# Adding the causal mask on VectorE instead of multiplying it in on TensorE, in the attention of a gated attention and expert layer

## The chip, the core and the metric

The kernel runs on one core of a Trainium2 chip. A core has five engines, each with its own stream of instructions: TensorE (PE in the rows, with its weight loads as PEld), VectorE (DVE), ScalarE (ACT), GpSimd (POOL) and SyncE (SP), which only issues transfers here. They wait for one another by counting semaphores. TensorE writes to PSUM; VectorE and ScalarE read from it. The metric is the time of one execution on the device, in microseconds (us).

## The reference

The input x has 4 sequences of 1024 tokens and 512 columns. What is computed, cut to what matters:

```python
xn = layernorm(x)
# attention: 16 heads of 128, 4 key/value heads
q = rope_and_scale(xn @ Wq); k = rope_and_scale(xn @ Wk); v = xn @ Wv
scores = einsum('bhqd,bhkd->bhqk', q, k) / sqrt(128)
scores = where(tril, scores, -inf)            # causal
s = softmax(scores) @ v, all heads side by side, @ Wo
# experts: 8 of them, the best 2 for each token, by their router weights
g = silu(experts(xn))
out = x + s * g
```

The causal mask concerns only the 128 x 128 block on the diagonal of each query tile: blocks to its right are never computed, blocks to its left are allowed in full.

## The kernel before, in words

`build` runs three stages one after the other: `stage_route` (normalisation, router), `stage_experts` (the expert matrices, until about 2542 us) and `stage_attention`, to which the change belongs. Every matrix product is made of three, from operands split into a high and a low part: high x high, high x low, low x high.

The attention works in rounds. A round `it` is one sequence and one key/value head with its 4 query heads, so there are 16. A round has eight steps `i`, 0 to 7, one for each tile of 128 queries. Tile `i` sees keys 0 to 128(i+1), so the scores of a head are 128 x 128(i+1). Three tiles are in flight at a time. In step `i` TensorE

- turns the probabilities of tile i-1 (`turn`, L1203, into `a_ppt`) and multiplies them with v (`use`, L1215, into `a_po`), key tile by key tile,
- projects q, k and v of tile i+1 (`q_part` L1139, `kv` L1154),
- makes the scores of heads 2 and 3 of tile i (`scores`, L1189, into `a_ps`),
- multiplies the output of tile i-2 with Wo (`wo_part`, L1232, into `a_pm`),
- and at the end turns the rotated q and k of tile i+1 (`turn_qk`, L1165 and L1170) and makes the scores of its heads 0 and 1.

`slot_plan` deals these pieces out into slots between the key tiles, by costs that are numbers in the program; all engines follow the same plan. The order on each engine is therefore written out. The scores of head h lie in `a_ps0` or `a_ps1` (h modulo 2), and TensorE writes the scores of head h+2 there once ScalarE has read those of head h.

The mask is a fourth matmul behind the three of the last chunk of columns (L1192): the identity times a matrix that holds 0 and -1e30. Both are rounded copies, `a_ident_r` and `a_mask_r`, made by ScalarE at the stage's start (L1291, L1293). The last matmul of a head raises `scored`.

Behind it: VectorE takes the maximum of each row, negated (`maximum`, L1418, into `a_nmax`); ScalarE takes the exponential with it and the row's sum (L1312, into `a_prob`); VectorE inverts the sums of two heads (L1423, `a_recip`); GpSimd multiplies (L1056). ScalarE copies the turned probabilities from PSUM (L1322, `a_pth`), and VectorE makes the low part (L1430, `a_ptl`), for which `use` waits. For q and k the same pair is L1307 and L1440 (`a_qth`, `a_qtl`, `a_kth`, `a_ktl`); the scores of head 0 wait for `a_ktl`. VectorE's rotation of q and k is L1394 and L1398 (`a_rc`, `a_rs`), GpSimd adds the two (L1063, L1066, `a_qk`). Wo is split in step 2 (L1342, L1459) and the projections' weights in step 6 (L1335, L1454).

The last head group of each sequence finishes the output too: in 32 of the 128 steps GpSimd gathers the expert outputs of 128 tokens in two goes, VectorE mixes them (L1465, L1467), ScalarE takes the silu (L1346), VectorE multiplies and adds (L1475, L1478). VectorE does the mix ahead of `a_qtl`, the rest behind the second maximum of the step; the next gather waits for it. These are called mix steps below, the others ordinary steps. A step is counted here from one last mask matmul of head 1 to the next.

## Time and profile before

| what | value |
|---|---|
| time, median of 3 runs | 5063.06 us (5058.57 to 5067.95) |
| profiled execution, its own time | 5062.74 us |
| its span, first to last instruction | 5060.9 us |
| mean granted TensorE clock, as a share of full speed | 0.948 |
| TensorE busy, attention's ordinary stretches (2700 to 3000 us) | 286.38 of 300 us |
| TensorE busy, a stretch with mix steps (3000 to 3300 us) | 241.79 of 300 us |
| VectorE busy in the same two | 184.39 and 169.55 us |

A row of the timeline gives the start, the duration, the engine, the line, the operation, what it writes and reads, and in brackets how long the engine had idled and whose signal ended that. Durations of matmuls hold the time until the result is there, so they overlap: what a matmul costs a full engine is the distance from its start to the next one's. An engine's share of busy time says little by itself: which engine's work ends a step differs from step to step.

### The profile page before, as it was taken

The numbers are of one execution on the slowest core, as the hardware profiler recorded it, in microseconds if no ns is written. First come the engines' busy times: TensorE is split into PE (matmuls) and PEld (weight loads), VectorE is DVE, ScalarE is ACT, GpSimd is POOL, SyncE is SP. The second block draws the span as 40 slices with busy tenths as digits, with TensorE's granted clock in tenths as the row PEclk, the third lists the DMA queues.
The fourth block names the chain that finished last, engine by engine and source line by source line (L and its number), as shares of the span: only waits on it lengthen the run. The fifth ranks groups of instructions, "written<-read, shape, count | busy, mean of one in ns | idle before, by whom it ended". The sixth has DMA issues, their size and how long they took to land. (4 is left out here: it accounts for less than half of the span.)

```text
span 5060.9 us, 68819 instructions
## 1 busy us (share of the span) xinstructions
PE 4455.4 (88%) x23493; PEld 3903.1 (77%) x23494; DVE 2153.0 (43%) x3749; ACT 1723.4 (34%) x3406; POOL 1131.5 (22%) x1599
## 2 busy tenths in 40 slices
PE   6408999999999999999979997899978999789985
PEld 6407888888888888888868886688767887678874
DVE  3203222222222222222246665566655565566654
ACT  1003222222222222222234444444444444444442
POOL 0140000000000000000023334333343333433333
PEclk9759999999999999999989998999989999899997
DMA  5503222222222221222130013200132001310013
GB/s 194 176 12 116 77 77 77 77 77 77 77 77 77 77 65 51 77 77 77 57 86 22 22 36 88 53 22 22 39 90 57 14 22 51 90 44 22 13 40 69
DMA packets 234047, 325.20 MB, mean 64 GB/s; under 512 B 16522, under 2 KB 130874, under 8 KB 233850
## 3 DMA queue, kind: packets, MB, share of 16 engines
q1 hardware_dynamic: 187226, 218.11, 13.6%
q0 software_dynamic: 27184, 69.00, 5.8%
q10 hardware_dynamic: 19440, 35.40, 1.8%
q8 instruction: 132, 2.16, 0.2%
q14 instruction: 65, 0.53, 0.0%
HBM read 240.25 MB, written 82.19 MB: 64 GB/s over the span
## 5 line engine op out<-in xcount | busy, mean ns | idle before, releaser
L602 PE MATMUL e_up<-e_up_hi,e_xth 128*128 128x448 f32 x2144 | 795.9, 371 | 12.1 <-DVE e_xtl L725 12.0
L602 PE MATMUL e_up<-e_up_hi,e_xtl 128*128 128x448 f32 x2144 | 783.7, 366 | 0.0
L602 PE MATMUL e_up<-e_up_lo,e_xth 128*128 128x448 f32 x2144 | 783.2, 365 | 0.0
L1056 POOL TENSOR_SCALAR a_prob<-a_prob,a_recip 128x896 f32<-128x896 f32 (+7 forms) x512 | 395.5, 784 | 1026.4 <-DVE a_recip L1423 1025.5
L731 DVE TENSOR_TENSOR e_htl<-e_ht,e_hth 128x512 fp32r<-128x512 f32 (+1 forms) x270 | 155.7, 618 | 916.0 <-ACT e_hth L670 916.0
L1430 DVE TENSOR_TENSOR a_ptl<-a_ppt,a_pth 128x512 fp32r<-128x512 f32 x576 | 386.5, 686 | 351.8 <-ACT a_pth L1322 347.1
L1322 ACT ACTIVATE a_pth<-a_ppt 128x512 fp32r<-128x512 f32 x576 | 332.8, 596 | 567.7 <-PE a_ppt L1203 567.4
L1312 ACT ACTIVATE a_prob<-a_ps,a_nmax 128x896 f32<-128x896 f32 (+7 forms) x512 | 378.9, 741 | 326.9 <-DVE a_nmax L1418 326.8
L572 POOL DMA_INDIRECT e_xg<-xn_rows,e_idx x135 | 139.3, 1032 | 1561.0 <-PE e_px L593 1544.8
L1189 PE MATMUL a_ps<-a_kth,a_qth 128*128 128x512 f32 (+3 forms) x768 | 297.4, 387 | 195.0 <-DVE a_ktl L1440 195.0
L602 PEld LDWEIGHTS e_up<-e_up_hi,e_xth 128*128 128x128 f32 x2144 | 403.9, 188 | 45.9 <-issue 12.5
L602 PEld LDWEIGHTS e_up<-e_up_lo,e_xth 128*128 128x128 f32 x2144 | 404.3, 189 | 31.6
L602 PEld LDWEIGHTS e_up<-e_up_hi,e_xtl 128*128 128x128 f32 x2144 | 403.5, 188 | 31.5
L1418 DVE TENSOR_REDUCE a_nmax<-a_ps 128x1 f32<-128x896 f32 (+7 forms) x512 | 375.8, 750 | 77.6 <-PE a_ps L1192 71.8
L619 PE MATMUL e_py<-e_down_hi,e_hth 128*128 128x512 f32 x945 | 381.4, 404 | 7.6 <-DVE e_htl L731 7.2
L1203 PE MATMUL a_ppt<-a_ident,a_prob 128*128 128x128 f32 x2304 | 345.0, 283 | 32.2 <-issue 26.2
L619 PE MATMUL e_py<-e_down_lo,e_hth 128*128 128x512 f32 x945 | 370.4, 392 | 0.0
L619 PE MATMUL e_py<-e_down_hi,e_htl 128*128 128x512 f32 x945 | 370.4, 392 | 0.0
L1203 PEld LDWEIGHTS a_ppt<-a_ident,a_prob 128*128 128x128 f32 x2304 | 284.0, 146 | 82.3 <-issue 29.0
L1189 PEld LDWEIGHTS a_ps<-a_kth,a_qth 128*128 128x128 f32 x768 | 155.1, 202 | 233.6 <-issue 184.8
L745 DVE TENSOR_TENSOR e_h<-e_up,e_gate 128x448 f32<-128x448 f32 x268 | 165.7, 618 | 345.1 <-ACT e_gate L693 345.1
L1189 PE MATMUL a_ps<-a_ktl,a_qth 128*128 128x512 f32 (+3 forms) x768 | 280.5, 365 | 0.0
(197 smaller groups left out, 8949.1 us busy)
## 6 DMA issues: line engine op xcount, KB each, us to landing
e_ring<-in_L_ffn_w SPq DMA_DIRECT2D x204, 448.0 KB, 4.0
expert_out<-e_yo ACTq DMA_DIRECT2D x135, 256.0 KB, 2.0
a_raw<-in_L_attn_Wq SPq DMA_DIRECT2D x16, 1024.0 KB, 5.2
a_raw<-in_L_attn_Wo SPq DMA_DIRECT2D x16, 1024.0 KB, 5.2
expert_out<-r_zrow SPq DMA_DIRECT2D x2, 6144.0 KB, 33.6
r_xin<-in_L_attn_x SPq DMA_DIRECT2D x8, 1024.0 KB, 9.4
xn_rows<-r_xn SPq DMA_DIRECT2D x8, 1024.0 KB, 6.9
xt_hi<-r_xth SPq DMA_DIRECT2D x8, 1024.0 KB, 4.1
```

The costliest lines, as they stand in the source:

```text
L572: nc.gpsimd.indirect_dma_start(xg[:, :], None, sc.xn, bass.IndirectOffsetOnAxis(idx[:, 0:1], 0)).then_inc(gathered, 16)
L602: last = nc.tensor.matmul(p_up[c][w][:, 0:HN], xs[:, d, :], ws[buf][:, w, d, c * HN:(c + 1) * HN], start=(n == 0), stop=(n == 3 * DC - 1))
L619: last = nc.tensor.matmul(p_y[:, :], hs[:, m, :], ws[buf][:, m, :], start=(n == 0), stop=(n == 3 * MC - 1))
L731: nc.vector.tensor_tensor(htl[:, a:b, :], p_ht[i][:, 0:(b - a) * P].rearrange("p (m t) -> p m t", t=P), hth[:, a:b, :].bitcast(F32), ALU.s ...
L745: nc.vector.tensor_tensor(h[:, c * HN:(c + 1) * HN], p_up[c][1][:, 0:HN], gate[:, c * HN:(c + 1) * HN], ALU.mult).then_inc(h_ready, 1)
L1056: nc.gpsimd.tensor_scalar(a, a, recip[i % 2][:, h:h + 1], 1.0, ALU.mult, ALU.mult).then_inc(normed, 1)
L1189: last = nc.tensor.matmul(dst[:, a:b], q[:, h, :], k[:, a:b], start=(n == 0), stop=(n == 2 and not diagonal))
L1203: last = nc.tensor.transpose(p_pt[r % 2][:, h * P:(h + 1) * P], prob[i % 2][:, h, k * P:(k + 1) * P], ident[:, :])
L1312: nc.scalar.activation(prob[i % 2][:, h, 0:n], p_s[h % 2][:, 0:n], ACT.Exp, bias=nmax[i % 2][:, h:h + 1], accum_out=total[i % 2][:, h:h + ...
L1322: nc.scalar.activation(pth[n % 2][:, :], p_pt[r % 2][:, :], ACT.Copy).then_inc(p_hi, 1)
L1418: nc.vector.tensor_reduce(nmax[i % 2][:, h:h + 1], p_s[h % 2][:, 0:(i + 1) * P], AX_X, ALU.max, negate=True).then_inc(maxed, 1)
L1430: nc.vector.tensor_tensor(ptl[n % 2][:, :], p_pt[r % 2][:, :], pth[n % 2][:, :].bitcast(F32), ALU.subtract).then_inc(p_lo, 1)
```

## The change

The mask matmul and its two rounded operands go. VectorE adds the mask, unrounded, to the diagonal columns of the scores in PSUM, waits for that by a semaphore of its own, `masked`, and then takes the maximum over all columns as before. `scored` is now raised by the last of the score matmuls themselves. VectorE waits once for the mask at the start of the stage; TensorE's and ScalarE's waits for the copies go.

```diff
-        ident_r = sb("a_ident_r", [P, P], F32R)
         mask = sb("a_mask", [P, P])
-        mask_r = sb("a_mask_r", [P, P], F32R)
...
                 for a in range(0, width, 512):
                     b = min(a + 512, width)
-                    diagonal = b == width
-                    parts = ((qth, kth), (qth, ktl), (qtl, kth))
-                    for n, (q, k) in enumerate(parts):
-                        last = nc.tensor.matmul(dst[:, a:b], q[:, h, :], k[:, a:b],
-                                                start=(n == 0), stop=(n == 2 and not diagonal))
-                    if diagonal:
-                        last = nc.tensor.matmul(dst[:, b - P:b], ident_r[:, :], mask_r[:, :], start=False, stop=True)
+                    for n, (q, k) in enumerate(((qth, kth), (qth, ktl), (qtl, kth))):
+                        last = nc.tensor.matmul(dst[:, a:b], q[:, h, :], k[:, a:b], start=(n == 0), stop=(n == 2))
                 last.then_inc(scored, 1)
...
             pe.wait_ge(ident_done, 2)
-            pe.wait_ge(ident_split, 1)
-            pe.wait_ge(mask_split, 1)
...
         def _(act):
-            act.wait_ge(ident_done, 2)
-            nc.scalar.activation(ident_r[:, :], ident[:, :], ACT.Copy).then_inc(ident_split, 1)
-            act.wait_ge(mask_done, 2)
-            nc.scalar.activation(mask_r[:, :], mask[:, :], ACT.Copy).then_inc(mask_split, 1)
...
             def maximum(it, i, h):
                 dve.wait_ge(scored, 4 * count(it, i) + h + 1)
+                d = p_s[h % 2][:, i * P:(i + 1) * P]
+                nc.vector.tensor_tensor(d, d, mask[:, :], ALU.add).then_inc(masked, 1)
+                dve.wait_ge(masked, 4 * count(it, i) + h + 1)
                 nc.vector.tensor_reduce(nmax[i % 2][:, h:h + 1], p_s[h % 2][:, 0:(i + 1) * P], AX_X, ALU.max,
                                         negate=True).then_inc(maxed, 1)
...
             dve.wait_ge(acc_zero, 1)
+            dve.wait_ge(mask_done, 2)
```

TensorE before, at the end of step 7 and the start of the next step 0: v times the probabilities, scores of heads 0 and 1 of tile 0, then the turning of probabilities.

```order
L1215 MATMUL a_po<-a_pth,a_vl 128x512
L1176 ISA
L1182 ISA
L1189 MATMUL a_ps<-a_kth,a_qth 128x128
L1189 MATMUL a_ps<-a_ktl,a_qth 128x128
L1189 MATMUL a_ps<-a_kth,a_qtl 128x128
L1192 MATMUL a_ps<-a_mask_r,a_ident_r 128x128
L1189 MATMUL a_ps<-a_kth,a_qth 128x128
L1189 MATMUL a_ps<-a_ktl,a_qth 128x128
L1189 MATMUL a_ps<-a_kth,a_qtl 128x128
L1192 MATMUL a_ps<-a_mask_r,a_ident_r 128x128
L1199 REGISTER_ALU
```

TensorE now, at the same place.

```order
L1207 MATMUL a_po<-a_pth,a_vl 128x512
L1173 ISA
L1179 ISA
L1184 MATMUL a_ps<-a_kth,a_qth 128x128
L1184 MATMUL a_ps<-a_ktl,a_qth 128x128
L1184 MATMUL a_ps<-a_kth,a_qtl 128x128
L1184 MATMUL a_ps<-a_kth,a_qth 128x128
L1184 MATMUL a_ps<-a_ktl,a_qth 128x128
L1184 MATMUL a_ps<-a_kth,a_qtl 128x128
L1191 REGISTER_ALU
```

Only the two mask matmuls are gone; nothing else on TensorE moved. The lines are 5 to 8 lower in the changed program.

VectorE before, in step 6: the low part of turned probabilities, a quarter of the projections' weights, the maximum of head 3, and what follows until `a_ktl`.

```order
L1430 TENSOR_TENSOR a_ptl<-a_ppt,a_pth 128x512
L1453 ISA
L1454 TENSOR_TENSOR a_wl<-a_raw,a_wh 128x768
L1417 REGISTER_ALU
L1418 TENSOR_REDUCE a_nmax<-a_ps 128x1
L1429 REGISTER_ALU
L1430 TENSOR_TENSOR a_ptl<-a_ppt,a_pth 128x512
L1453 REGISTER_ALU
L1454 TENSOR_TENSOR a_wl<-a_raw,a_wh 128x768
```

VectorE now, at the same place.

```order
L1418 TENSOR_TENSOR a_ptl<-a_ppt,a_pth 128x512
L1441 ISA
L1442 TENSOR_TENSOR a_wl<-a_raw,a_wh 128x768
L1402 REGISTER_ALU
L1404 TENSOR_TENSOR a_ps<-a_ps,a_mask 128x128
L1406 TENSOR_REDUCE a_nmax<-a_ps 128x1
L1417 REGISTER_ALU
L1418 TENSOR_TENSOR a_ptl<-a_ppt,a_pth 128x512
L1441 REGISTER_ALU
L1442 TENSOR_TENSOR a_wl<-a_raw,a_wh 128x768
```

One add stands ahead of the maximum, with no register instruction between them. It is the same at each of the 512 maxima.

## Rows read from the trace of the kernel before

**Rows 1.** The page, part 1: busy us, share, instructions, of the whole span.

```profile
PE 4455.4 (88%) x23493; PEld 3903.1 (77%) x23494; DVE 2153.0 (43%) x3749; ACT 1723.4 (34%) x3406; POOL 1131.5 (22%) x1599
```

**Rows 2.** Busy time by stretch: steps 4 and 6, a round, a mix step.

```profile
core 0: us, PE busy (x) PEld busy (x) DVE busy (x) ACT busy (x) POOL busy (x), PEclk, DMA share, GB/s
...
2899.69:2916.41 16.72, 16.72 (x99) 14.48 (x99) 10.11 (x19) 7.13 (x16) 5.59 (x8) 1.00 0.00 1
...
2934.56:2956.55 21.99, 20.24 (x112) 17.06 (x112) 15.84 (x25) 11.83 (x22) 6.45 (x8) 1.00 0.11 39
...
2835.91:2975.83 139.92, 133.05 (x758) 114.37 (x758) 86.43 (x156) 62.29 (x141) 44.34 (x64) 0.99 0.06 20
3068.73:3095.00 26.27, 20.89 (x106) 17.68 (x105) 14.01 (x24) 10.74 (x21) 11.57 (x14) 0.84 0.34 80
```

**Rows 3.** Waits from 2570 us on: us in total, times, longest.

```profile
PE a_ps L1189 <- DVE a_ktl L1440: 194.3, 42, 8.5
```

**Rows 4.** Groups by form, 2400 to 5060 us: busy us, mean ns, idle before.

```profile
L1192 PE MATMUL a_ps<-a_mask_r,a_ident_r 128*128 128x128 f32 x512 | 125.1, 244 | 0.0
```

**Rows 5.** Timeline, TensorE, end of step 6: start us, us, what.

```profile
2955.04 0.22 PE L1192 MATMUL a_ps<-a_mask_r,a_ident_r 128*128 128x128 f32 x1
2955.10 0.45 PE L1189 MATMUL a_ps<-a_kth,a_qth 128*128 128x512 f32 x1
2955.39 0.40 PE L1189 MATMUL a_ps<-a_ktl,a_qth 128*128 128x512 f32 x1
2955.62 0.40 PE L1189 MATMUL a_ps<-a_kth,a_qtl 128*128 128x512 f32 x1
```

**Rows 6.** Timeline, TensorE, in a mix step, at the lower clock.

```profile
3066.59 0.31 PE L1192 MATMUL a_ps<-a_mask_r,a_ident_r 128*128 128x128 f32 x1
3066.70 0.73 PE L1189 MATMUL a_ps<-a_kth,a_qth 128*128 128x512 f32 x1
```

**Rows 7.** Timeline, VectorE: rotation of k, and the mix, whose second waits.

```profile
2845.12 0.29 DVE L1394 TENSOR_TENSOR a_rc<-a_ps,a_rot 128x128 f32<-128x128 f32 x1 [0.49 <-ACT a_vr L1300]
2845.32 0.28 DVE L1398 TENSOR_TENSOR a_rs<-a_ps,a_rot 128x128 f32<-128x128 f32 x1
...
3061.04 0.49 DVE L1465 TENSOR_SCALAR a_yg<-a_yg,a_wcol 128x512 f32<-128x512 f32 x1 [6.89 <-DMA a_yg<-expert_out,a_idx]
3061.56 0.75 DVE L1467 SCALAR_TENSOR_TENSOR a_yg<-a_yg,a_wcol 128x512 f32<-128x512 f32 x1
```

**Rows 8.** Timeline, all engines, start of step 0.

```profile
2836.67 0.48 DVE L1418 TENSOR_REDUCE a_nmax<-a_ps 128x1 f32<-128x128 f32 x2
...
2836.99 0.37 ACT L1312 ACTIVATE a_prob<-a_ps,a_nmax 128x128 f32<-128x128 f32 x1 [0.95 <-DVE a_nmax L1418]
...
2837.97 0.69 DVE L1430 TENSOR_TENSOR a_ptl<-a_ppt,a_pth 128x512 fp32r<-128x512 f32 x1 [0.82 <-ACT a_pth L1322]
...
2838.76 0.19 PEld L1215 LDWEIGHTS a_po<-a_pth,a_vh 128*128 128x128 f32 x1
```

**Rows 9.** Timeline, GpSimd and TensorE's weight loads, step 1.

```profile
2860.03 1.29 POOL L1063 TENSOR_TENSOR a_qk<-a_rc,a_rs 128x512 f32<-128x512 f32 x1
...
2861.37 0.43 PEld L1165 LDWEIGHTS a_ppt<-a_ident,a_qk 128*128 128x128 f32 x4 [0.20 <-POOL a_qk L1063]
```

**Rows 10.** Timeline, ScalarE and TensorE, step 2.

```profile
2868.27 2.21 ACT L1342 ACTIVATE a_woh<-a_raw 128x512 fp32r<-128x512 f32 x4
...
2873.34 0.50 PE L1232 MATMUL a_pm<-a_woh,a_oth 128*128 128x512 f32 x1 [1.55 <-DVE a_rs L1398]
```

**Rows 11.** Timeline, VectorE and TensorE's weight loads, start of step 5.

```profile
2918.19 0.69 DVE L1430 TENSOR_TENSOR a_ptl<-a_ppt,a_pth 128x512 fp32r<-128x512 f32 x1 [0.56 <-ACT a_pth L1322]
...
2919.21 0.19 PEld L1215 LDWEIGHTS a_po<-a_pth,a_vh 128*128 128x128 f32 x1
```

**Rows 12.** Timeline, ScalarE and TensorE, end of step 6.

```profile
2948.01 1.01 ACT L1312 ACTIVATE a_prob<-a_ps,a_nmax 128x896 f32<-128x896 f32 x1 [0.28 <-DVE a_nmax L1418]
...
2953.56 0.49 PE L1189 MATMUL a_ps<-a_kth,a_qth 128*128 128x512 f32 x1 [1.75 <-DVE a_ktl L1440]
```

**Rows 13.** Timeline, VectorE, end of step 0 of a mix round.

```profile
3175.13 0.68 DVE L1445 TENSOR_TENSOR a_otl<-a_po,a_oth 128x512 fp32r<-128x512 f32 x1
3175.74 0.41 DVE L1418 TENSOR_REDUCE a_nmax<-a_ps 128x1 f32<-128x256 f32 x1
```

More of the change, by code:

```diff
@@ L887, in stage_attention @@
         p_m = bank("a_pm")
-        ident_done, ident_split, mask_done, mask_split = (
-            sem("a_ident_done"), sem("a_ident_split"), sem("a_mask_done"), sem("a_mask_split"))
+        ident_done, mask_done, masked = sem("a_ident_done"), sem("a_mask_done"), sem("a_masked")
         tables_loaded, pos_ready, acc_zero = sem("a_tables_loaded"), sem("a_pos_ready"), sem("a_acc_zero")
```

## The prediction, made before the changed kernel was run

> **What bounds the kernel now.** I read the busy shares of the page first, then the span cut into attention steps, then the waits, then the timeline round the mask.
>
> TensorE is busy for 88% of the span, VectorE for 43% [rows 1]. That is an average over stages; the change touches only the attention stage, from 2542 us on. There the program repeats a round of eight steps (query tiles 0 to 7 of one head group). Cut at the score matmuls that end each step, an ordinary round takes 139.92 us with TensorE busy for 133.05. Step 4 has no idle time at all (16.72 of 16.72), step 6 has 1.75 us of it, and a step that also mixes the expert outputs takes 26.27 us and has 5.4 [rows 2]. There are 16 rounds' worth of steps, 128 in all: 96 ordinary ones and 32 with the mix. So in most ordinary steps TensorE itself sets the time, and an instruction taken off it pays. But TensorE's largest wait, for VectorE's `a_ktl`, is 194.3 us in 42 places [rows 3], the most of them the mix steps and step 6 of each round. There the chain through VectorE sets the time, and an instruction put on it costs.
>
> **What the removed matmuls are worth.** 512 mask matmuls, 4 per step, listed with a mean of 244 ns [rows 4]. That is a latency. What counts is the distance between starts: the mask starts at 2955.04, the next matmul 0.06 later, and the one after it only 0.29 after that, where two 512-wide matmuls otherwise lie 0.23 apart [rows 5]. A mask thus takes 0.06 + 0.06 = 0.12, and I use 0.11, since the rounding of these rows allows 0.10 to 0.12. The last mask of a step is followed by transposes, whose own distance is shorter, so I give it only its 0.06. Behind a 128-wide score matmul (tiles 0 and 4) it is 0.11 again. An ordinary step therefore saves 0.40, in tiles 0 and 4 up to 0.44. At the lower granted clock, behind the long waits of mix steps, mask to next matmul is 0.11 [rows 6], twice as long.
>
> On TensorE alone the sum is 512 x 0.10 = about 52 us. It is an upper end, not the forecast.
>
> The Trainium skill, "TensorE: Matmul & The Clock Gate", section "Back-to-back issue gap", has N/2.4 + about 2.5 ns for a matmul by itself, 56 ns for the mask's 128 columns, and says that this under-counts where weights are loaded for each matmul. By the bare formula a mask would be worth 0.06; by the caveat, more, and with that the trace agrees (0.06 to the next start and as much again behind it).
>
> **What the add costs.** VectorE gets 512 adds of 128 x 128 with one operand and the result in PSUM, and the maximum waits for each. The nearest rows are the 128 x 128 multiplies from PSUM: 0.28 long, and 0.20 apart when the second doesn't wait [rows 7]. A wait of VectorE for its own previous instruction shows in the mix: 0.49 from 3061.04, the next starts at 3061.56, so 0.03 after the end [rows 7]. So the add moves the maximum by 0.28 + 0.03 = 0.31. Bounds: 0.20 if the wait costs nothing, 0.55 if the result in PSUM costs as much again as the whole instruction (no row shows VectorE writing PSUM; 0.28 + 0.28 rounded). I take 0.33, next to the lower rows, and call it d.
>
> **Where d is on the path.** VectorE is half idle, so this is a matter of order, not of throughput. Step by step, for one ordinary round (a minus is time gained):
>
> - Step 0. At the end of a step VectorE does a_otl, two maxima, then the first two a_ptl. The first maximum releases ScalarE's exponential (2836.99), behind which stand the two copies of the transposed probabilities, then VectorE's a_ptl at 2837.97, done 0.69 later, at 2838.66. TensorE's weights for the matmul that needs it load at 2838.76 [rows 8]: 0.10 to spare, and some 0.07 more before the matmul is late. The chain gets d longer, and TensorE arrives 0.22 earlier, since two masks are gone. It stalls for 0.33 + 0.22 - 0.17 = 0.38, so of 0.44 only 0.06 is left: -0.06.
> - Step 1. The same chain goes on into VectorE's reciprocal and GpSimd's queue (two normalisations, four halves of v, then the add of the rotated q, 2860.03 to 2861.32). TensorE's transposes of q wait for it at 2861.37 [rows 9]. All four masks of this tile lie ahead of that wait, so their gain vanishes in it, and d comes on top, less some 0.06 of play: +0.27.
> - Step 2. ScalarE's splitting of Wo stands behind the same exponentials (2868.27), VectorE's part behind it, then the rotation of q, and TensorE waits 1.55 for that [rows 10]. Masks lost, d added: +0.33.
> - Step 3. Slack is large. The last mask stands ahead of a short wait for the rotated k, and is lost; 0.17 + 0.11 remain: -0.28.
> - Step 4. No wait, nothing near: -0.44.
> - Step 5. a_ptl ends at 2918.88, the weights load at 2919.21 [rows 11]: 0.33 to spare. The chain loses d, and TensorE comes 0.17 earlier (one mask of 0.11, one of 0.06). Its matmul has some 0.07 of play here too. Stall 0.33 + 0.17 - 0.40 = 0.10, of 0.40 saved: -0.30.
> - Step 6. Masks 1 to 3 count (-0.28), the fourth and d don't: the exponential behind the last maximum comes 0.28 late for it already, ScalarE's splitting of the weights stands behind, VectorE's behind that, then a_ktl, for which TensorE waits 1.75 [rows 12]. So d is on the path in full: -0.28 + 0.33 = +0.05.
> - Step 7. Like step 5, but the first maximum waits for TensorE, whose signal now comes 0.06 earlier: stall 0.05, so -0.35.
>
> Sum: -0.06 + 0.27 + 0.33 - 0.28 - 0.44 - 0.30 + 0.05 - 0.35 = -0.78 a round, times 12 ordinary rounds = -9.4 us.
>
> **Mix steps.** Their length is a loop: mix, a_ktl, scores of two heads, second maximum, gate, gathers, mix. The two masks of that stretch run at the lower clock: about 0.2 for the one between the heads and 0.1 for the last, 0.3 together; the second maximum gets d. That is +0.03 for each of 29. In step 0 of three batches VectorE isn't waiting for TensorE: a_otl starts at 3175.13, the maximum directly behind at 3175.74 [rows 13], so both adds count, +0.66 each. In about ten steps the loop goes on through TensorE to the k and v projection, with one more mask ahead, -0.1 each. Together 0.9 + 2.0 - 1.0 = +2 us.
>
> **What costs nothing.** The two copies on ScalarE and the waits for them stood ahead of the first weights, for which ScalarE waited anyway; the new wait of VectorE for the mask comes when that has long been built. In the loop body, the adds for heads 2 and 3 stand behind the rotation of q, and VectorE idles ahead of its next a_ptl in every ordinary step, so d goes into idle time there, step 6 excepted.
>
> The profiled execution took 5062.74 us, the median of the runs is 5063.06, which is the same. 5062.7 - 9.4 + 2 = **5055 us**.
>
> **Rivals.**
> - The wait is free. d is then 0.20, as between the two multiplies of rows 7. d is on the path in 7 of 8 steps of 12 rounds (84, counting the small ones) and in some 34 mix steps, so each 0.1 of it is worth about 12 us. 5055 - 0.13 x 118 = 5040. For it: the pair stands 0.20 apart. Against it: that pair has no wait, and the mix's pair has one and shows the end waited for. The Trainium skill, "VectorE: DVE Perf Modes", section "The DRAIN you can't avoid", reports the same time for eight copies with and without a semaphore; by that rule this rival would hold, but the mix's rows speak for the later start.
> - TensorE alone decides: all masks count, adds nowhere: 5062.7 - 52 = 5011. Against it stand rows 8 to 12.
> - Slower: the add's write to PSUM is dear. At d = 0.55 every place above moves 0.22 further: 5055 + 0.22 x 118 = 5081. It decides from d = 0.48 on (5055 + 0.15 x 118 = 5073). From about 0.5 also VectorE's two adds in a row reach the a_ptl behind them. Nothing in the rows excludes it, and nothing suggests it.
> - A mask is worth only 0.06. The change still masks, but TensorE's stream hardly shortens: the round comes out at about +0.1, the mix steps at +7: 5071.
> - That the change doesn't do what it says: a 128-wide add can't be folded away, and TensorE's list of instructions is shorter by the masks, so I give this nothing.
>
> **How the numbers follow.** About 0.2%, 10 us, is what a measurement of this kernel can tell from no change. Forecast, 5047 to 5064: 0.60. Free wait: 0.13. TensorE alone: 0.03. Slower: 0.16. Cheap masks: 0.08. Of the forecast's 0.60, 0.19 lies below 5053; with the two rivals below that is faster 0.35. Slower is the third rival's 0.16 and 0.02 of the fourth: 0.18. The rest, 0.47, is no change that can be told. The range of eight in ten takes the free wait in and goes up to d = 0.50: 5039 to 5075.
>
> **What would show it.** In the profile after: the add listed at 0.28 (0.27 to 0.35), the maximum starting 0.03 behind its end; scores of step 6 waiting 2.1 us rather than 1.75 for a_ktl; w0 of step 2 waiting about 2.1 rather than 1.55, and step 1 with a wait of 0.7 at the transposes of q; new short waits of TensorE for a_ptl in steps 0 and 5; step 4 at 16.3 rather than 16.72; an ordinary round 139.1. If step 0 shows no stall, the play was larger than I took it and the time is lower; if mix steps grow by over 0.3 each, the loop holds more of d than I counted.

## The result, and the profile after

The changed kernel takes 5086.27 us (median of 7 runs, 5079.69 to 5091.69), the kernel before on the same chip 5064.37 (7 runs, 5058.57 to 5069.22): 1.004 times as long, 95% interval 1.0029 to 1.0052. The forecast was 5055, with a range of 5039 to 5075. The change costs 22 us where I had it gain 8.

The page of the changed kernel, part 1, answers to [rows 1]:

```profile
PE 4447.7 (87%) x22981; PEld 3865.7 (76%) x22982; DVE 2294.4 (45%) x4261; ACT 1724.9 (34%) x3404; POOL 1128.8 (22%) x1599
```

512 matmuls are gone from TensorE, 512 adds have come to VectorE, and ScalarE lost its two copies. The add itself, in the groups by form (busy us, mean ns, idle before):

```profile
L1404 DVE TENSOR_TENSOR a_ps<-a_ps,a_mask 128x128 f32<-128x128 f32 x512 | 149.1, 291 | 56.1 <-PE a_ps L1184 54.0
```

and in the timeline at the end of step 1 (compare [rows 7] and [rows 13]):

```profile
2874.26 0.29 DVE L1404 TENSOR_TENSOR a_ps<-a_ps,a_mask 128x128 f32<-128x128 f32 x1
2874.58 0.56 DVE L1406 TENSOR_REDUCE a_nmax<-a_ps 128x1 f32<-128x384 f32 x1
```

0.29 long, the maximum 0.32 after the add's start: the delay d is what I took (0.33). The waits of TensorE that I had named are there as well: at w0 in step 2, and for `a_ktl` in step 6.

```profile
2882.32 0.51 PE L1224 MATMUL a_pm<-a_woh,a_oth 128*128 128x512 f32 x1 [2.23 <-DVE a_rs L1383]
2882.66 0.40 PE L1224 MATMUL a_pm<-a_wol,a_oth 128*128 128x512 f32 x1
...
2883.44 0.63 PE L1224 MATMUL a_pm<-a_wol,a_oth 128*128 128x512 f32 x1
2883.87 0.63 PE L1224 MATMUL a_pm<-a_woh,a_otl 128*128 128x512 f32 x1
...
2962.79 0.49 PE L1184 MATMUL a_ps<-a_kth,a_qth 128*128 128x512 f32 x1 [2.20 <-DVE a_ktl L1428]
```

The wait of step 2 was 1.55 [rows 10] and is 2.23; that of step 6 was 1.75 [rows 12] and is 2.20. What I had not looked for is in the rows behind the first wait: half a microsecond later the same 512-wide matmuls last 0.63 instead of 0.40 and lie 0.43 apart instead of 0.23. The stretches show it as the granted clock (step 2, step 4, two of step 6, step 3; columns as in [rows 2]):

```profile
2873.63:2889.90 16.27, 14.04 (x68) 11.73 (x68) 11.83 (x25) 7.16 (x18) 6.14 (x8) 0.90 0.32 97
2909.36:2925.62 16.26, 16.26 (x96) 14.02 (x95) 11.21 (x23) 7.13 (x16) 5.58 (x8) 1.00 0.00 0
2801.54:2825.01 23.47, 21.26 (x109) 17.54 (x109) 17.50 (x29) 12.19 (x23) 6.46 (x8) 0.93 0.12 45
2943.41:2965.40 21.99, 19.79 (x109) 16.53 (x108) 16.87 (x29) 11.90 (x22) 6.46 (x8) 1.00 0.07 27
2889.90:2909.36 19.46, 16.24 (x81) 13.26 (x80) 10.44 (x24) 6.11 (x15) 5.13 (x8) 0.91 0.00 1
```

and the kernel before has for steps 2 and 3 of the same round:

```profile
2865.27:2879.66 14.39, 12.84 (x72) 11.05 (x72) 10.70 (x21) 7.16 (x18) 6.12 (x8) 1.00 0.38 112
2879.66:2899.69 20.03, 16.46 (x85) 13.92 (x84) 9.41 (x19) 6.33 (x15) 5.17 (x8) 0.91 0.01 2
```

Step 4 is 0.46 shorter (16.72 in [rows 2]). Step 2 is 1.88 longer, of which only 0.68 is wait: for the rest TensorE works at the lower of its two levels (1.2 instead of 2.4 GHz). Step 6 comes in two lengths, 21.99 to 22.02 and 23.11 to 23.60; the long one shown has a granted clock of 0.93, the short one 1.00.

All steps, cut as before, mean us and TensorE's idle time in brackets. "Ordinary" are 12 or 13 of a kind; the change is over all of them (the three steps 3 at a batch's end are counted in).

| step | before | after | change in all | forecast in all |
|---|---|---|---|---|
| 0 | 17.81 (0.16) | 17.84 (0.29) | +0.4 | -0.8 |
| 1 | 10.89 (0.11) | 11.13 (0.64) | +3.1 | +3.5 |
| 2 | 14.33 (1.51) | 16.07 (2.18) | +22.6 | +4.3 |
| 3 | 18.83 (2.63) | 19.06 (2.79) | +2.8 | -3.4 |
| 4 | 16.71 (0) | 16.24 (0) | -5.6 | -5.3 |
| 5 | 18.16 (0) | 17.79 (0) | -4.4 | -3.6 |
| 6 | 21.98 (1.75) | 22.80 (2.20) | +9.8 | +0.6 |
| 7 | 19.28 (0) | 19.12 (0) | -1.9 | -4.2 |
| mix steps | 756.3 in all | 750.6 in all | -5.7 | +2 |
| until the first step | 2570.2 | 2573.3 | +3.1 | 0 |

The sum of the changes is +24, the spans differ by 23.9 (5060.9 and 5084.8).

For what follows, the loops of the program matter. A loop body is one round, and it begins with step 3. An outer loop runs over three batches (sequences); in each, an inner loop goes through the body three times, and a copy of the round with the mix steps follows. A last loop of three rounds does the fourth sequence. So the program jumps back ten times: six times inside the batches, twice at a batch's end, twice in the last loop.

Step 3 seems unchanged, but its rows are not. Before, TensorE stopped there with nothing to wait for; now VectorE does, and TensorE waits for it. Before, at the start of step 3:

```profile
2879.66 0.22 PE L1192 MATMUL a_ps<-a_mask_r,a_ident_r 128*128 128x128 f32 x1
2883.06 1.96 PE L1203 MATMUL a_ppt<-a_ident,a_prob 128*128 128x128 f32 x8 [3.18 <-issue]
```

After, at the same place:

```profile
2890.14 1.04 PE L1195 MATMUL a_ppt<-a_ident,a_prob 128*128 128x128 f32 x8
...
2896.74 0.69 DVE L1418 TENSOR_TENSOR a_ptl<-a_ppt,a_pth 128x512 fp32r<-128x512 f32 x1 [4.54 <-issue]
2897.48 0.80 PE L1207 MATMUL a_po<-a_pth,a_vh 128*128 128x512 f32 x1 [2.86 <-DVE a_ptl L1418]
```

The page's part on the queues has one that carries instructions for each of the two, q8 falling and rising with TensorE's list and q14 with VectorE's (runs 7 and 8 will show ScalarE's instructions on q14 as well). Before:

```profile
q8 instruction: 132, 2.16, 0.2%
q14 instruction: 65, 0.53, 0.0%
```

After:

```profile
q8 instruction: 57, 0.93, 0.1%
q14 instruction: 98, 0.80, 0.1%
```

q8 lost 75 packets, q14 gained 33. So there were two theories to test: (1) the granted clock falls behind a wait that grew from 1.5 to 2.2 us; (2) at the loop's end one engine fetches its body again, before TensorE, after VectorE, and the two losses happen to be alike. A third stands in some of the expectations as the rival: that the adds are dear wherever they stand, by contention in PSUM.

### The profile page after: what moved, and what is told of

It reads as the page before. It is cut to its first block and busy times, and to the rows that moved or that the text cites. A ratio compares the mean times of both kernels' runs of the same rounds, so it can differ in the third digit from the quotient of the medians.

```text
span 5084.8 us, 68304 instructions
## 1 busy us (share of the span) xinstructions
PE 4447.7 (87%) x22981; PEld 3865.7 (76%) x22982; DVE 2294.4 (45%) x4261; ACT 1724.9 (34%) x3404; POOL 1128.8 (22%) x1599
## 5 line engine op out<-in xcount | busy, mean ns | idle before, releaser
L1406 DVE TENSOR_REDUCE a_nmax<-a_ps 128x1 f32<-128x896 f32 (+7 forms) x512 | 388.0, 758 | 17.5
L1184 PE MATMUL a_ps<-a_kth,a_qtl 128*128 128x512 f32 (+3 forms) x768 | 284.8, 371 | 0.0
```

Source lines behind the costliest of these rows:

```text
L1184: last = nc.tensor.matmul(dst[:, a:b], q[:, h, :], k[:, a:b], start=(n == 0), stop=(n == 2))
L1406: nc.vector.tensor_reduce(nmax[i % 2][:, h:h + 1], p_s[h % 2][:, 0:(i + 1) * P], AX_X, ALU.max, negate=True).then_inc(maxed, 1)
```

## The experiments

Ratios are to the kernel before, run on the same chip in the same series.

**1. Tile 2 back on TensorE.** The split is by a function `on_pe(i, h)`; VectorE adds where it is false.

```diff
+def on_pe(i, h):
+    return i == 2
...
-                    diagonal = b == width
+                    diagonal = b == width and on_pe(i, h)
...
+                if not on_pe(i, h):
+                    nc.vector.tensor_tensor(d, d, mask[:, :], ALU.add).then_inc(masked, 1)
+                    dve.wait_ge(masked, len(DVE_MASKS) * it + DVE_MASKS.index((i, h)) + 1)
```

> The changed kernel, but the mask of tile 2 (its four heads) is again a matmul; 28 of the 32 adds of a round stay on VectorE. Clock theory: in the changed kernel TensorE waits 2.2 us instead of 1.55 for the rotation of q in step 2, its granted clock falls behind that wait, and step 2 takes 16.27 us instead of 14.39, of which some 1.2 us are the slower clock. With tile 2 as before the wait is 1.55 to 1.6 again, the clock stays high, step 2 takes 14.4, and the kernel gets 13 x 1.87 = 24 us faster than the changed one: about 5062 us, ratio to before 1.000. Rival, the add itself is dear wherever it stands (contention in PSUM): only the wait's own growth of 0.7 us a step comes back, 9 us, 5077 us.

Measured: 5063.38 us, ratio 0.9999 (0.999 to 1.0008). Step 2 is 14.04 in every ordinary round but the first:

```profile
2867.64:2881.68 14.04, 12.48 (x71) 10.74 (x71) 10.36 (x21) 7.16 (x18) 6.13 (x8) 1.00 0.36 112
...
2875.71 0.50 PE L1240 MATMUL a_pm<-a_woh,a_oth 128*128 128x512 f32 x1 [1.56 <-DVE a_rs L1406]
```

Taking back four adds a round of 32 took away as much as the whole net loss; the rival of contention had 5077. Step 2 alone gives 27 us back. Step 6 still has its long rounds (22.98 on the mean), and step 3 its stall.

**2. The removal alone.** Neither engine masks, so the scores above the diagonal count too; all else is as in the changed kernel.

```diff
-                d = p_s[h % 2][:, i * P:(i + 1) * P]
-                nc.vector.tensor_tensor(d, d, mask[:, :], ALU.add).then_inc(masked, 1)
-                dve.wait_ge(masked, 4 * count(it, i) + h + 1)
```

> The changed kernel without the adds: nothing is masked, so the output is another one. This is the change's gain by itself. If only the order counts, an ordinary round loses 0.44, 0, 0, 0.28, 0.44, 0.40, 0.28, 0.40 us in steps 0 to 7, 2.2 together, 27 us in 12 rounds, and the mix steps about 0.3 each, 10 us: 5027 us. Clock theory: step 2's wait grows by the lost masks alone to about 1.9 us; if the clock falls there too, 15 us come back and it is 5042 us. Contention theory: 5027 us or less, since nothing is added.

Measured: 5007.85 us, 0.9889 (0.9874 to 0.9904). That is below what either theory had been given (5027 and 5042), and it is where contention had it (5027 or less). The profile shows why it says nothing for contention: step 3 is at 15.08 to 15.13 inside the batches, where both real kernels have 19.5 to 20.7, with 58 and 65 packets on the two queues. The removal takes TensorE's stall away, and no add brings VectorE's. Step 3 is 37 us shorter in all, where the expectations had 3.

**3. The add alone**, with the mask matmuls kept.

```diff
+                nc.vector.tensor_tensor(d, d, mask[:, :], ALU.add).then_inc(masked, 1)
+                dve.wait_ge(masked, 4 * count(it, i) + h + 1)
                 nc.vector.tensor_reduce(...)
```

> The kernel before with the adds on top of the mask matmuls (the mask counts twice, which changes nothing but a very negative number): the change's cost by itself. By order alone d = 0.32 adds 0.15, 0.27, 0.32, 0, 0, 0, 0.32, 0 us in steps 0 to 7, 13 us in 12 rounds, and up to 0.32 in each mix step, 10 us: 5087 us. Clock theory: step 2's wait is about 1.9 us; if the clock falls, 15 us more, 5102 us. Code theory (VectorE's loop body is longer and its first instructions behind the loop's end come later): step 3 waits for a_ptl, 5 us more in two or three of them, 12 us more, up to 5114 us.

Measured: 5117.49 us, 1.0112 (1.0097 to 1.0128), with 123 and 98 packets: both queues fetch. The time is near the highest expectation (5114), but not by its terms: step 3 is as long as before (18.79 and 18.83 on the mean), since the two engines' stalls overlap; steps 2 (+12) and 6 (+15) and the mix steps (+10) make most of the 44 us of the profiled execution. In steps 2 of runs 2 and 3 TensorE waits 1.90 us in every ordinary round but the first, and the step is either 14.33 or 15.93 in the one, 14.72 or 16.30 in the other. Same work, same wait, 1.6 apart. The long kind comes in five of twelve rounds in both.

**4. Masks where each is cheap.** TensorE masks tiles 1 and 2 and head 3 of tile 6, whose adds lie on the chains to the waits of steps 1, 2 and 6; VectorE adds the other 23 of 32.

```diff
+    return i in (1, 2) or (i == 6 and h == 3)
```

> TensorE masks where VectorE is on the path (tiles 1 and 2, and head 3 of tile 6), VectorE adds elsewhere (23 of 32). Clock theory: steps 1 and 2 as before (10.9 and 14.4 us), step 6 has a wait of 1.75 to 1.8 and the high clock, 21.7 us; steps 4, 5 and 7 keep their gain of 0.47, 0.37 and 0.24. That is 24 + 3 + 10 to 13 us less than the changed kernel: 5047 to 5050 us, ratio to before 0.997. Contention theory: gains in proportion to the adds taken away, 9/32 of 45 us, 5073 us. Code theory: two steps 3 still take 5 us longer than before, else 5040 us would be reached.

Measured: 5034.38 us, 0.995 (0.9936 to 0.9964). Step 2 is 14.04 to 14.06 in all ordinary rounds but the first (13.36), step 6 is 21.64 to 21.70 in all: the clock never falls there. This beats both kernels. It is also some 13 us less than the 5047 to 5050 expected, and that part was luck: step 3 went down as well, to 18.11 on the mean, with 86 packets on q8. TensorE's stall stays in three of the six jumps inside the batches and is gone from the last loop.

**5 and 6. A delay in step 2 and nothing else.** The kernel before, with one or two fills of 128x384 on VectorE ahead of the rotation of q.

```diff
+                    for t in idle:
+                        nc.vector.memset(t[:, :], 0.0)
```

> The kernel before (mask matmuls, no add) with one fill of 128x384 on VectorE in step 2 of each round, between the splitting of Wo and the rotation of q, where nothing covers it. By the nearest row (a fill of 128x512 lasts 0.485 us) it moves the rotation by some 0.32 us. TensorE's wait at w0 in step 2 goes from 1.55 to about 1.9. Theory of the clock: the extra length does not stop at the 0.32. In the two kernels with waits of 1.85 to 1.9 (removal alone, add alone) the step was either about 0.3 or about 1.6 to 1.9 us longer. So step 2 comes out at a mean between 14.7 and 16.3, with both kinds in the list, and the total at 5064 + 4 to + 22, say 5077. Rival (a delay costs what it lasts): every ordinary step 2 is 14.65, total 5068.

> The same with two fills, 0.64 us in all: TensorE's wait at w0 in step 2 goes from 1.55 to about 2.2, as long as in the changed kernel, with the mask matmuls still there and VectorE without a single add. Theory of the clock: every ordinary step 2 is 14.33 + 0.64 + 1.6 = 16.6 (the changed kernel has 16.07), with TensorE's granted clock below 1 in the stretch behind the wait, and the total 5064 + 12 x 2.2 = 5091. Rival (a delay costs what it lasts; the changed kernel's step 2 is long for another reason, the adds): step 2 is 15.0 with the clock at 1, total 5072.

Measured: 5061.31 us, 1.0002 (0.9993 to 1.0012), and 5070.9 us, 1.002 (1.0011 to 1.003). With one fill TensorE waits 1.90, and step 2 is 14.74 in ten rounds and 16.34 in two. With two it waits 2.31 and has 16.7 in seven rounds and 15.14 in five (the first round of all is shorter in every kernel and left out). Two rounds of the second kernel, first the timeline behind the wait, then the stretch:

```profile
2876.34 0.62 PE L1233 MATMUL a_pm<-a_woh,a_oth 128*128 128x512 f32 x1 [2.32 <-DVE a_rs L1399]
2876.76 0.63 PE L1233 MATMUL a_pm<-a_wol,a_oth 128*128 128x512 f32 x1
...
4120.62 0.50 PE L1233 MATMUL a_pm<-a_woh,a_oth 128*128 128x512 f32 x1 [2.31 <-DVE a_rs L1399]
4120.96 0.40 PE L1233 MATMUL a_pm<-a_wol,a_oth 128*128 128x512 f32 x1
```

```profile
2867.52:2884.21 16.69, 14.37 (x72) 12.13 (x72) 11.38 (x23) 7.16 (x18) 6.12 (x8) 0.90 0.31 96
4111.80:4126.94 15.14, 12.83 (x73) 11.04 (x72) 11.38 (x23) 7.16 (x18) 6.12 (x8) 1.00 0.35 106
```

The wait is the same to 0.01 us, the instructions are the same, and the step is 1.55 longer where the clock fell. No add is in this kernel. Theory 1 holds for the mechanism, though not as I had written it: I expected the loss in every round of run 6, and it came in seven of twelve. In the changed kernel it came in all twelve, with a shorter wait (2.23), and in run 7 also in all twelve, at 1.91. Within this kernel a longer wait had it more often: 1.55, 1.90, 2.31 had 0, 2 and 7 of 12. Across kernels the length alone does not decide; what else does is open. In no ordinary step 2 or 6 with a wait of up to 1.76 did it come, in any kernel, the first round left out.

The totals, taken alone, would speak for the rival: theory 1 had 5077 and 5091, the rival 5068 and 5072, measured are 5061 and 5071. The steps show that this is a coincidence. Step 2 costs 8 and 21 us more than before, and step 3 gives 7 and 12 back, because TensorE's stall at the loop's end shrank: from 26.2 us in all to 21.0 and 16.7, with the same 132 packets. Why it shrinks behind a later step 2 is open.

**7 and 8. Fewer instructions, a first try.** Four semaphores in one common scale, so that waits share registers; in run 7 on the changed kernel, in run 8 on the mixed one.

```diff
-                last.then_inc(scored, 1)
+                last.then_inc(scored, rise(it, i, h, HEADS))
...
-                dve.wait_ge(p_hi, KT * it + n + 1)
+                dve.wait_ge(p_hi, p_level(it, n))
```

> The changed kernel (all 32 adds a round on VectorE) with fewer instructions in the loop body and the same work in the same order: four semaphores (scored, exped, p_hi, p_lo) and the add's own count in one common scale, so that neighbouring waits share a register's value, and one wait of VectorE that others imply is left out. The body of a round has 267 rows on VectorE instead of 288 (the kernel before: 256), and 678 on TensorE instead of 690 (before: 722). Theory of instruction fetch at the loop's end: VectorE's loop of 256 rows did not stall there and that of 288 did; if 267 fits, step 3 falls from 19.06 to about 15.1 (what it was with neither engine fetching), in 12 ordinary and 4 mix steps, and the time to 5086 - 50 = about 5035. If 267 is still too long, it stays. Rival (step 3 is long because of the adds' own work): 19.06 and 5086, less at most 5 us for the rows saved.

> The same saving of rows on the version with 23 adds and 9 mask matmuls a round (TensorE masks tiles 1 and 2 and head 3 of tile 6): 258 rows on VectorE instead of 302, 687 on TensorE instead of 699. That version had 5034 us, with step 3 at 18.11, TensorE and VectorE both fetching a little. Theory of fetch: both bodies are now about as short as bodies that did not stall (256 and 690), step 3 falls to 15.2, and the time to 5034 - 16 x 2.9 = about 4988. Rival (rows don't matter): 5034.

Measured: 5075.7 us, 1.0035 (1.0021 to 1.0049), and 5063.53 us, 1.0006 (0.9997 to 1.0015), the second 29 us worse than without. The edit did the opposite of its aim. The traces hold 337 instructions of VectorE a round instead of 298 and 310 of ScalarE instead of 251: each signal that raises a semaphore by more than one came out as an instruction of its own there (67 a round on VectorE, where the kernel before has 8 of that kind). On TensorE it did not. q14 went up to 111 and 153 packets. Whose stall that is, the waits tell: in run 7 it is ScalarE, whose `a_pth` starts late with "issue" ahead of it eight times (16.4 us in all, 2.1 at most; inside the batches and in the last loop). VectorE, with the longest body of all, 337 instructions, has none in these places. In run 8 ScalarE stalls eight times too (17.3 us in all), and VectorE inside the batches besides. Each pass that is fetched again brings q14 some 5.5 packets: 33 over six in the changed kernel, 46 over eight of ScalarE in run 7 (5.8), 88 in run 8, which is sixteen: eight of ScalarE and eight of VectorE, though VectorE's two in the last loop show no stall. On q8 it is 9.4: 75 over eight in the kernel before.

**9 to 12. Shorter loop bodies.** One semaphore for each head, and one each for q and k, so that most waits of a step compare with the same register and every signal raises by one.

```diff
-        scored, maxed, exped = sem("a_scored"), sem("a_maxed"), sem("a_exped")
+        scored, maxed, exped = ([sem(f"a_{n}{h}") for h in range(GROUP)] for n in ("scored", "maxed", "exped"))
...
-                dve.wait_ge(scored, 4 * count(it, i) + h + 1)
+                dve.wait_ge(scored[h], count(it, i) + 1)
```

In run 12 the short loop is padded again:

```diff
+                    if i not in (2, 6):
+                        for k in range(8):
+                            nc.vector.memset(pad[:, k:k + 1], 0.0)
```

> The changed kernel (all masks added on VectorE), with a shorter list of instructions and the same work in the same order. The counters of scores, maxima, exponentials and masks are split into one for each head, those of the turned and split q and k into one for q and one for k; each then counts up by one per step, so that most waits of a step compare with the same register and fewer registers are computed. No signal rises by more than one (raising by more cost VectorE and ScalarE an instruction each time in the two kernels with the common scale). In the loop body VectorE has 239 instructions instead of 288 (the kernel before 256), TensorE 660 rows instead of 690. Theory of instruction fetch at the loop's end: neither engine stalls there, ordinary step 3 is 15.1 to 15.6 instead of 19.06, the fetches of the two engines' queues stay at some 58 and 65, and the time is 5086 - 12 x 3.7 = about 5042. Rival (the adds' work makes step 3 long): step 3 stays at 19.0 and the time within 10 us of 5086.

> The kernel before (all masks by TensorE) with the same split counters: 207 instructions on VectorE instead of 256, 692 rows on TensorE instead of 722. It is the fair partner of the short loop with all adds: what lies between the two is the change without any fetch at the loop's end. Theory of fetch: TensorE stalled in step 3 of the kernel before (2.63 of idle time); with 692 rows it does not, step 3 is 15.3 instead of 18.83, the time 5064 - 12 x 3.5 = about 5022. Rival (that stall is not fetch): step 3 stays at 18.8 and the time at 5064.

> The version with 23 adds and 9 mask matmuls a round (TensorE masks tiles 1 and 2 and head 3 of tile 6; 5034 us) with the same split counters: 242 instructions on VectorE instead of 302, 669 rows on TensorE instead of 699. Theory of fetch: step 3 falls from 18.11 to about 15.2, the rest stays, so 5034 - 12 x 2.9 = about 5000. Theory of the clock: steps 2 and 6 keep waits of 1.55 and 1.75 and lengths of 14.0 and 21.7. Rival (rows don't matter): 5034.

> The short loop with all adds, with eight fills of one column each in steps 0, 1, 3, 4, 5 and 7, where VectorE idles 0.86 to 1.97 us ahead of a_qtl: 287 instructions in VectorE's loop body again, as in the changed kernel, with TensorE at 660 rows. The fills lie in idle time. Theory of fetch: VectorE stalls at the loop's end again, ordinary step 3 is 17 to 19 instead of 15.1 to 15.6, and the time some 25 to 45 us above the short loop with all adds. Rival (it was the waits' registers and not the count of instructions): step 3 as in the short loop, the time within 6 us of it.

| run | us | ratio (95%) | step 3 inside the batches | packets q8, q14 |
|---|---|---|---|---|
| 9, all adds | 5049.21 | 0.9986 (0.9976 to 0.9995) | 14.98 to 15.0 | 57, 64 |
| 10, before | 5035.77 | 0.9957 (0.994 to 0.9973) | 15.16 in two, 18.8 to 20.3 in four | 96, 60 |
| 11, mixed | 5001.72 | 0.9895 (0.9878 to 0.9911) | 14.99 to 15.0 | 57, 63 |
| 12, all adds, padded | 5036.37 | 0.9962 (0.9948 to 0.9976) | 14.98 to 15.02 | 57, 65 |

Inside the batches, step 3 came out as theory 2 has it in runs 9 and 11. The times did so only in part. The kernel before has 5054.7 us in this series, so by the ratios run 9 is 7 us below it, where 22 were expected (5042 against 5064), and run 11 is 53 below (64 expected). What is missing in run 9 stands at a batch's end, where the jump goes further back: step 3 takes 24.32 and 23.86 there, with a stall of VectorE of up to 7.3 us, and 20.24 and 22.49 in run 11. Run 10 came out half: TensorE's queue still fetched in four of the six jumps inside the batches. Run 12 contradicts the rule as I had it. I expected it 25 to 45 us above run 9, and it is 13 below, about what the two steps 3 at a batch's end are shorter (17.81 and 17.74). Its body has as many instructions as the changed kernel's (298 traced in both), and neither queue fetches more; it begins 16 places later in VectorE's list, since the fills of steps 0 and 1 also stand ahead of the loop. So the count alone does not decide. There was a hint in the changed kernel itself: the loop of the last sequence has the same body at another place of the list, and its steps 3 take 14.98 and 14.99 while those of the batches take 19.46 to 20.71.

**13 and 14. The same bodies at another place.** 16 fills of one column on VectorE, or 40 transposes on TensorE, once, at the start of the stage.

```diff
+            for k in range(16):
+                nc.vector.memset(pad[:, k:k + 1], 0.0)
             dve.wait_ge(acc_zero, 1)
```

```diff
+            for _ in range(40):
+                nc.tensor.transpose(p_pt[0][:, 0:P], ident[:, :], ident[:, :])
```

> The changed kernel with 16 fills of one column each on VectorE, once, at the start of the attention stage, while VectorE waits for the first weights; the loop body is untouched (all adds, 298 instructions carried out per round), but every instruction of the loop stands 16 places later in VectorE's list. Theory of position: in the changed kernel the rounds inside the batches stalled at the loop's end (step 3 about 20) and those of the last loop, with the same instructions at another place, did not (14.98, 14.99); in the padded short loop, whose body also had 298 instructions and began 16 places later, none stalled. So the stall hangs on where the loop lies, not only on how long it is: step 3 falls to about 15.0, 17.8 to 24 where a batch ends, and the time to 5086 - 35 = about 5050. Rival (something else in the short loop removed it, fewer registers or shorter TensorE list): step 3 stays at 19 to 20, time 5086.

> The kernel before with 40 transposes more on TensorE, once, at the start of the attention stage, where TensorE waits for the first weights; the loop body is untouched, but begins 80 instructions later in TensorE's list (a transpose is two). Theory of position: TensorE's stall of about 3 us at the end of the loop body goes too, step 3 falls from 18.83 to about 15.3 (it was 15.1 where TensorE's queue fetched nothing), and the time to 5055 - 12 x 3.5 = about 5015 to 5022, faster than the changed kernel by the whole of the clock's loss and more. Rival (TensorE's body of 1641 instructions is too long wherever it lies): step 3 at 18.8, time within 5 us of before.

Measured: 5040.39 us, 0.9955 (0.9938 to 0.9972), for the changed kernel moved, 10 us less than expected, and 5023.59 us, 0.9926 (0.9909 to 0.9943), for the kernel before moved, about as expected. Step 3 of a round, from the traces of run 13 and run 14:

```profile
2878.38:2893.36 14.98, 14.62 (x81) 12.21 (x80) 10.52 (x24) 6.11 (x15) 5.13 (x8) 1.00 0.00 0
```

```profile
2871.02:2886.26 15.24, 14.85 (x86) 12.66 (x84) 9.25 (x19) 6.12 (x15) 5.17 (x8) 1.00 0.00 0
```

19.46 and 20.03 before the moves, without an instruction of the body touched. At the loop's end TensorE now goes on without a pause (run 14; it was 3.18 <-issue):

```profile
2871.02 0.22 PE L1192 MATMUL a_ps<-a_mask_r,a_ident_r 128*128 128x128 f32 x1
2871.07 1.04 PE L1203 MATMUL a_ppt<-a_ident,a_prob 128*128 128x128 f32 x8
```

**15 and 16. The rule of blocks.** As in 13 with 110 fills; and the mixed version of run 4 with 76 fills and 40 transposes.

```diff
+            for k in range(110):
+                nc.vector.memset(pad[:, k:k + 1], 0.0)
```

> The changed kernel again, its loop moved by 110 places in VectorE's list instead of 16, by 110 fills of one column at the start of the stage. Theory of blocks: VectorE's queue fetches packets of 8.2 kB, 128 instructions; a loop body that lies in at most three such blocks is not fetched again, one that touches a fourth is. With one offset for the list that fits all loops measured so far (98 to 106 instructions stand ahead of the kernel's own), the body at 14 (changed kernel) touches four, at 30 (moved by 16) three, at 124 (moved by 110) four again; the last loop touches three in every case. So the stall comes back in the rounds inside the batches: step 3 about 20 there, 23 to 24 after a batch's end, 15.0 in the last loop, the queue back at about 98 packets, and the time at about 5080. Rival (any move away from the old place helps, or the fills themselves do): step 3 at 15.0 and 5040 as with 16.

> The version with 23 adds and 9 mask matmuls a round (5034 us, step 3 at 15.0 to 22.1 with both engines' queues fetching), its body untouched, moved by 76 instructions in VectorE's list and by 80 in TensorE's. By the theory of blocks VectorE's body (312 instructions) then lies in three blocks of 128 and TensorE's (1595) in seven of 256, in both kinds of loop. Expected: step 3 at 15.0, 18 after a batch's end, q8 at 57 to 59 and q14 at 64 to 66 packets, the time 5034 - 12 x 2.6 = about 5000, as the short loop with the mixed masks (5002), but with no counter changed. Rival (only a shorter body helps it): 5034.

Measured: 5057.66 us, 0.9988 (0.9978 to 0.9998), and 5006.99 us, 0.9889 (0.9872 to 0.9906). In run 15 the fetches are back in full (98 packets), and VectorE stalls eight times as in the changed kernel. Queue and waits of run 15:

```profile
q14 instruction: 98, 0.80, 0.1%
```

```profile
DVE a_ptl L1419 <- issue: 19.0, 8, 2.5
```

The waits of the changed kernel:

```profile
DVE a_ptl L1418 <- issue: 42.2, 8, 7.2
```

So whether it stalls was forecast rightly, how long was not: 2.5 us at most and step 3 at 16.7 to 16.8, not 20; at a batch's end 17.9, not 23 to 24; and 5058 us, not 5080. In the changed kernel the body begins some 4 instructions ahead of a block's end, here some 22 (by the count below); that the second block then arrives in time is my reading and not shown. Run 16 is about as expected (5000): step 3 at 14.99, 17.8 after a batch's end, 58 and 68 packets.

What the places say. A place is that of the body's first instruction in the kernel's own list for the engine. The table takes 110 instructions to stand ahead of VectorE's list and 240 ahead of TensorE's (or a whole number of blocks more); these two numbers are fitted, not read. For VectorE 109 to 113 fit both kinds of loop, inside the batches and the last, of all the kernels run. The 98 to 106 in the expectation of run 15 do not: with them run 7's body would touch four blocks, and it isn't fetched (ScalarE stalls there). For TensorE 238 to 242 fit all but one loop: the last of run 14 touches eight blocks and is not fetched (step 3 at 15.17 and 15.15). And eight blocks are not fetched at each pass: in run 4 it was three of six, in run 10 four of six. For TensorE the rule is thus shown one way, that seven blocks were never fetched again. Packets of 8.2 kB on q14 (0.53 MB in 65) and 16.4 kB on q8 (2.16 in 132) are 128 and 256 instructions of 64 bytes.

| body | engine | first place, length | blocks touched | fetched again |
|---|---|---|---|---|
| before | VectorE | 384, 266 | 3 | no |
| after, in the batches | VectorE | 398, 298 | 4 | yes |
| after, last loop | VectorE | 1086, 298 | 3 | no |
| run 13 | VectorE | 414, 298 | 3 | no |
| run 15 | VectorE | 508, 298 | 4 | yes |
| run 4 | VectorE | 390, 312 | 4 | yes |
| run 16 | VectorE | 466, 312 | 3 | no |
| run 7 | VectorE | 405, 337 | 3 | no |
| before | TensorE | 1764, 1641 | 8 | yes |
| run 14 | TensorE | 1844, 1641 | 7 | no |
| run 14, last loop | TensorE | 5130, 1639 | 8 | no |
| after | TensorE | 1735, 1577 | 7 | no |
| run 10 | TensorE | 1764, 1619 | 8 | in 4 of 6 |
| run 4 | TensorE | 1752, 1595 | 8 | in 3 of 6 |

The Trainium skill, "Runtime: NRT & Kernel Launch", section "Instruction fetch mechanics", has the instruction memory as a queue of 512 instructions for most engines and 2048 for TensorE, filled in blocks of 16 KiB while the current one runs, and says that a branch to a block outside of a window of two must fetch first. The traces differ from it in two points, and they decide: VectorE's block is 8.2 kB, not 16, and loops of three blocks (VectorE) and seven (TensorE) jump back without a fetch, where a window of two would fetch at each pass. The sizes of the whole queue that the same section of the Trainium skill states do go with the loops, by an estimate from them: four blocks of 128 are 512, eight of 256 are 2048, and with one block kept for fetching ahead, three and seven remain. That one is kept is my reading; no run shows it. That an instruction is 64 bytes is from the Trainium skill, "Vector Engine (DVE) Microarchitecture Reference", section "Instruction fetch and dispatch (NX sequencer)".

## Why the prediction was wrong

- **d = 0.33.** Right: 0.32, with the add at 0.291 and the start 0.03 behind its end.
- **Steps 4, 5, 1 and 0.** Right in size: -0.47 (forecast -0.44), -0.37 (-0.30), +0.24 (+0.27), and step 0 -0.08 (-0.06) in the twelve rounds behind the first; the +0.03 of the table's mean is the first one's, 1.4 longer. Step 1 has the wait at the transposes of q (0.96 at the weight load; I had 0.7). At the start of step 0 the profile lists an idle time of 0.13, where I forecast a stall of 0.38; but against run 2, which has no add, the step is 0.33 longer (18.42 and 18.09), so the cost was there.
- **Step 2, +0.33.** The failed step. The wait grew nearly as forecast (2.1, measured 2.23, which is 0.68 more: 0.33 of d and the masks ahead of it), but I priced it as the time it lasts. Behind the 2.2 us TensorE's granted clock fell, in all twelve ordinary rounds behind the first, and that cost another 1.2 us or more each. 18 of the 31 us by which I was off are here; runs 1 and 6 show it.
- **Step 6, +0.05.** The same: the wait is 2.20 (2.1 forecast), and in 7 of 12 rounds the step was long, 1.1 to 1.6 each. 9 us.
- **Step 3, -0.28.** The second failed step. Its own term was right: with no fetch in either, 15.27 to 14.99 is -0.28 (runs 14 and 13). But I took the rest of the step as given. I had the 3.18 us "issue" of TensorE at the loop's end before me and gave it no thought. The removal took it away (3.0 a round on the mean of twelve, 18.83 to 15.86 in run 14), and the 32 adds a round brought one of the same size on VectorE (3.4, 19.06 against 15.65 in run 13). The two left 6 us against the forecast.
- **Step 7, -0.35.** Measured -0.16 on the mean, -0.20 to -0.31 in nine rounds; behind three of the long steps 6 it was 0.3 to 0.5 longer than that. 2 us.
- **Mix steps, +2.** Measured -5.7, mostly in steps 6 and 7 of the batches; I did not follow it up. The start of the attention came 3.1 us later; not followed up either, and over these kernels it lies anywhere between 2564.6 and 2575.0.
- **The slower rival.** It had about the right time, 5081, and the wrong mechanism: d did not grow. Had the change been judged by the time alone, a dear PSUM write would have looked confirmed.
- **What the change is worth without the fetches.** The moved kernels, runs 14 and 13, compare it with no loop stall left but those at a batch's end: 5021.6 and 5035.5 by their profiles, so +14, which is steps 2 (+21.6) and 6 (+7.7) and the start (+4) less the gains of the others. With the masks dealt out (run 16, 5002.9) it is -19. The forecast's sum, -7.4, lies between.

## What to carry to other kernels

Price a wait of a busy TensorE not by its length but by what the granted clock does behind it: look for the nearest waits of that length in the trace and read the clock of the stretch, and move the work of the few steps that are near a fall (four of 32 adds here). Look at "issue" at the first instructions of a loop body before changing its length: a body that lies in one block less of the engine's list made step 3 some 5 us shorter at each jump inside the batches (20.03 to 15.24 on TensorE, 19.46 to 14.98 on VectorE; 1.7 from run 15's place), and can be had by moving the loop, without touching it. The version with both (mixed masks, runs 11 and 16) takes 5002 to 5007 us, 1.1% less than the kernel before, where the change as it stands costs 0.4%. Of the 1.1% the kernel before gets 0.7% by moving its loop alone (run 14); 0.4% is what dealing out the masks is worth.

## What was unexpected of the hardware

- Equal waits of 2.31 us were followed by the clock at 1.00 or at 0.90, 15.14 or 16.69 for the same step; at 1.55 it never fell in these steps, and at 1.91 it fell in all twelve rounds of run 7.
- VectorE's stall at the loop's end was up to 7.2 us in the changed kernel, TensorE's up to 3.2 in the one before. The latter has ten of TensorE's, 26.2 us in all:

```profile
PE a_ppt L1203 <- issue: 26.2, 10, 3.2
```

- The place of a body in the list decided more than its length: VectorE's 337 instructions of run 7 were not fetched again, the 298 of the changed kernel were.
- Raising a semaphore by more than one cost VectorE and ScalarE an instruction each time (59 more a round on ScalarE), TensorE none.
- VectorE's add from PSUM to PSUM, 128x128, took 0.291 us, as long as its multiplies from PSUM to SBUF (0.28, [rows 7]).
